# Normed-key attention: the second pair of block turns behind the next unit's first maxima, and other steps at new places in a unit

## The chip, the cores and the metric

One core of a Trainium2 chip runs the whole program. The metric is device microseconds of one execution. TensorE is PE in the profile, VectorE is DVE, ScalarE is ACT, GpSimd is POOL, and SyncE (SP) issues the transfers.

## The reference, cut to what matters

The program is a decoder of four layers with twelve sublayers. The one that the change touches is the fifth, a cross attention with normed keys and queries, four batches, 16 heads of 64, 256 queries and 1601 context rows plus one learned null key:

```python
xn = layer_norm(x, g_norm)
q = xn @ Wq
k, v = jnp.split(ctx @ Wkv, 2, axis=-1)
k = jnp.concatenate([nk, k], axis=2)      # null key first, 1602 keys
v = jnp.concatenate([nv, v], axis=2)
q = l2norm(q) * q_scale
k = l2norm(k) * k_scale
sim = jnp.einsum('bhid,bhjd->bhij', q, k) * SCALE
attn = softmax(sim)
out = jnp.einsum('bhij,bhjd->bhid', attn, v)
return layer_norm(out @ Wout, g_out)
```

All arithmetic is float32.

## The kernel before

`wide_attention` computes this sublayer. The work has two scales.

A *head set* `s` (16 of them: 4 batches times 4) is four heads: keys, queries and values for them are made once. A *unit* `n` (64 of them, 4 per head set) is one pair of heads with one tile of 128 queries against all 1602 keys.

The five engines run their own instruction streams, and every stream is written by walking one list, `plan`. The list is made by a loop over steps `n`; within a step there are seven slots (`t` = 0 to 6). An event that stands earlier in the list is earlier in the queue of every engine that takes part in it.

The events of a unit:

- `s1`: scores against the first 1024 keys, into the two PSUM tiles `ps_s` (one per head `h`); `s2`: against the other 578 keys, into the same tiles, after the exponentials have read them. Both wait for both heads' `exp_done`.
- `max1` (L2932) and `max2` (L2935, L2937): negated row maxima on VectorE. `max2` ends with a small `tensor_tensor` that takes the lesser of the two.
- `exp1`, `exp2` (L2849): exponentials on ScalarE into `probs`, double-buffered by unit. `factor` (L2853) is the correction for the first part, `lower` (L2895) applies it on GpSimd.
- `cross1` and `cross2` (L2687): 32x32 block turns on VectorE of the first 1024 and of the next 512 columns of `probs`, one per head, into `crossed[0]` and `crossed[1]`, which are single buffers: a turn waits until the transfers of the unit before have landed.
- `move` (L2711): four transfers that finish a transpose, `crossed` to `moved` (double-buffered). SP waits for the two turns of the part, and for `pv` of unit `n - 2`.
- `turn` (L2740, L2859): the last 66 keys by TensorE and a ScalarE copy.
- `pv` (L2756): 26 products with the values; first the chunks of part 1 (`cross2`'s), then the turned rest, then part 0 (`cross1`'s). `take` (L2865) copies the result out.

In step `n` of the list stand `s1`, `max1`, `exp1`, `s2`, `max2`, `exp2`, `factor` and `lower` of unit `n + 1`, `turn` and `cross1` of unit `n`, and `pv` and `take` of unit `n - 1`. `cross2` of unit `n + 1` stands at slot 4, behind its `exp2`.

The events of a head set are spread over the four steps from `a = 4s - 5` by slot numbers 0 to 27 (`K_AT`, `V_AT`, `KT_AT`):

- `k` (7 pieces) and `q`: projection on TensorE (L2772, L2781), copied by ScalarE to `raw` (L2821), squared by GpSimd to `sq` (L2882; three buffers, so square `r` waits for sum `r - 3`), summed by VectorE (`sum`, L2912) two slots behind the projection.
- `root`: a VectorE clamp (L2916, a `tensor_scalar` behind a drain), then logarithm and exponential on ScalarE (L2837, L2841). `scale` (L2889): GpSimd multiplies `raw`.
- `v` (7 pieces): projection (L2772), the even ones copied by ScalarE (L2827), the odd ones by VectorE (L2922).
- `kt` (7), `qt`: transposes of the scaled keys and queries (L2794), copied by ScalarE (L2833) and VectorE (L2926). `s1` of a new head set waits for these copies.
- For finished head sets: `invert` on VectorE (L2948 to L2954), `inv` (L2800, L2959) and `wo` (L2807, L2968).

TensorE writes `turn`, `k`, `q`, `v`, `kt`, `qt`, `inv`, `wo` and `pv` into a ring of four PSUM banks in the order of the list. An event waits until the bank of the event four before it (`units[rank - 4]`) has been copied out.

The text below calls the four steps of a head set u0 to u3: u0 is the step `a` (slots 0 to 6), u1 the next (7 to 13), u2 (14 to 20) and u3 (21 to 27). 15 head sets are made while units run; the last four units run with none being made.

Of the kernel before, what the change touches and what calls it, by code (L numbers as in the profile page):

```python
# [2510 lines left out]
def cosine_cross(m, early):  # L2511


    nc = m.nc
    with ExitStack() as ctx:
        place = Place(nc, ctx, "cosine")
        xnT = place.sbuf("xnT", [P, B * T])
        normed_columns(m, early, xnT)
        wide_attention(m, early, xnT)
        norm_rows(m, m.dram["L1_xattn_g_out"])  # L2520


def wide_attention(m, early, xnT):
# [10 lines left out]
    N = 4 * NS  # L2534
# [6 lines left out]
    SLOTS = 7  # L2541
# [3 lines left out]
    def put(step, slot, *events):  # L2545

        for e in events:
            slots.setdefault(SLOTS * step + slot, []).append(e)

    K_AT, V_AT, KT_AT = (0, 1, 2, 4, 5, 7, 8, 9), (10, 12, 14, 15, 18, 21, 25), (16, 17, 19, 20, 22, 23, 24, 26)  # L2550
    for s in range(NS):
        a = 4 * s - 5
        making = [("k", s, u) for u in range(KU)] + [("q", s, 0)]
        for i, e in enumerate(making):
            put(a, K_AT[i], e)
            put(a, K_AT[i] + 2, ("sum",) + e[1:] if e[0] == "k" else ("sum", s, 7))
        put(a, 12, ("root", s, 0))
        for u in range(KU):
            put(a, V_AT[u], ("v", s, u))
        for u in range(8):  # L2560
            put(a, 12 + u, ("scale", s, u))
        for u in range(8):
            put(a, KT_AT[u], ("kt", s, u) if u < KU else ("qt", s, 0))
        if s % 4 == 3 and s // 4 + 2 < B:
            put(a, V_AT[-1], ("load", s // 4 + 2, 0))
        put(a + 10, 6, ("invert", s, 0))
        put(a + 11, 3, ("inv", s, 0))
        put(a + 11, 6, ("wo", s, 0))

    plan = []  # L2570
    for n in range(-5, N + 4):
        ahead = 0 <= n + 1 < N
        if ahead:
            plan += [("s1", n + 1, 0), ("max1", n + 1, 0)]
        for t in range(SLOTS):
            if t == 0:
                plan += slots.get(SLOTS * n, [])
            if t == 1 and 0 <= n < N:
                plan.append(("turn", n, 0))
            if t:  # L2580
                plan += slots.get(SLOTS * n + t, [])
            if ahead:
                plan += {0: [("exp1", n + 1, 0)], 1: [("max1", n + 1, 1)], 2: [("exp1", n + 1, 1)]}.get(t, [])
            if t == 2:
                if 0 <= n < N:
                    plan += [("cross1", n, 0), ("cross1", n, 1), ("move", n, 0)]
                if 0 <= n - 1 < N:
                    plan.append(("pv", n - 1, 0))
                if ahead:
                    plan.append(("s2", n + 1, 0))  # L2590
                if 0 <= n - 1 < N:
                    plan.append(("take", n - 1, 0))
                if ahead:
                    plan += [(kind, n + 1, h) for h in range(2) for kind in ("max2", "exp2", "factor", "lower")]
            if t == 4 and ahead:
                plan += [("cross2", n + 1, 0), ("cross2", n + 1, 1), ("move", n + 1, 1)]

    RING = 4
    by_dve = lambda e: e[0] in ("qt", "inv", "wo") or (e[0] == "v" and e[2] % 2 == 1)
# [2079 lines left out]
```

## Time and profile before

| | |
|---|---|
| runs | 3794.42, 3801.66, 3803.16 us; median 3801.66 |
| the profiled execution's own time | 3797.35 us |
| its span | 3795.6 us, 1.75 us less than its time |
| mean granted TensorE clock | 0.909 |
| busy share of the span | PE 81%, DVE 72%, ACT 49%, POOL 34% |
| the wide attention's units, first `s1` to the end of the last `pv` | 625.9 to 1496.9 us (each head set but the last takes 53.6 or 55.1 us, the first 51.8) |

The profile has one execution. A row of its timeline gives the start, the length, the engine, the line, the operation with its tiles and shapes, how many instructions were merged, and in brackets how long the engine idled before it and what it then waited for. Instructions of one engine overlap by some 0.1 us.

### The profile page before, as it was taken

The page shows a single profiled execution, that of the slowest core. Times are in us where ns is not written, and L with a number is a line of the kernel's source. Part 1 is how long each engine was busy: PE and PEld are TensorE (multiplying, and loading weights), DVE is VectorE, ACT ScalarE, POOL GpSimd, SP SyncE. Part 2 cuts the span into 40 slices and gives each one's busy share as a digit, 9 for nine tenths or more (in the row PEclk, how much of TensorE's full clock was granted, in tenths as well). Part 3 has the DMA queues.
Part 4 walks back from the last instruction along what each step waited for, and adds up shares of the span by engine and source line. Part 5 has one row for each costly group of instructions (what it writes and reads, how often), then busy time and mean ns, then how long its engine had stood idle before and what let it go on. Part 6 is the DMA issues. An engine that isn't in the chain of part 4 may idle for free. (4 is left out here: it accounts for less than half of the span.)

```text
span 3795.6 us, 89447 instructions
## 1 busy us (share of the span) xinstructions
PE 3090.0 (81%) x36918; PEld 2138.9 (56%) x36918; DVE 2721.1 (72%) x4523; ACT 1878.2 (49%) x3378; POOL 1272.3 (34%) x836
## 2 busy tenths in 40 slices
PE   7575897888888885756549668999999996999996
PEld 4554655666666664731123345666666665667774
DVE  5424475788778886369977777888888874777773
ACT  1331344555555553359961234665656663445553
POOL 1102203555555552410021236656656651000000
PEclk9786887999999998788868889999999998999998
DMA  1022402555545554820000212121121111010000
GB/s 41 5 73 86 130 1 66 120 129 116 124 113 123 120 119 104 253 76 1 1 5 2 65 42 61 44 60 35 50 62 33 35 26 45 10 20 20 12 2 12
DMA packets 162431, 231.67 MB, mean 61 GB/s; under 512 B 26642, under 2 KB 101066, under 8 KB 161260
## 3 DMA queue, kind: packets, MB, share of 16 engines
q1 hardware_dynamic: 159020, 219.72, 22.7%
q8 instruction: 295, 4.83, 0.5%
q0 software_dynamic: 3008, 6.23, 0.4%
q14 instruction: 108, 0.88, 0.1%
HBM read 86.63 MB, written 10.94 MB: 26 GB/s over the span
## 5 line engine op out<-in xcount | busy, mean ns | idle before, releaser
L2849 ACT ACTIVATE wide_probs<-wide_ps_s,wide_nm 128x1024 f32<-128x1024 f32 (+1 forms) x256 | 237.2, 927 | 239.3 <-DVE wide_nm L2937 134.4
L2895 POOL TENSOR_TENSOR wide_probs<-wide_probs,wide_factor 128x1024 f32<-128x1024 f32 x128 | 239.8, 1895 | 290.2 <-ACT wide_factor L2853 290.2
L2732 PE MATMUL wide_ps_s<-wide_KQ 64*128 64x512 f32 (+1 forms) x1024 | 221.0, 548 | 85.3 <-ACT wide_probs L2849 72.6
L2383 ACT ACTIVATE narrow_probsT<-narrow_ps 128x512 f32<-128x512 f32 (+1 forms) x448 | 220.0, 580 | 133.6 <-PE narrow_ps L2287 131.2
L4045 POOL TENSOR_TENSOR local_turn<-local_turn 128x1024 f32<-128x1024 f32 x96 | 226.7, 2370 | 157.8 <-DVE local_turn L4103 157.2
L2437 DVE TENSOR_REDUCE narrow_part<-narrow_ps 128x1 f32<-128x512 f32 x384 | 242.2, 684 | 43.9 <-PE narrow_ps L2270 41.3
L3252 DVE TENSOR_TENSOR bonds_strain<-peri_in_moved 128x1568 f32<-128x1568 f32 (+15 forms) x128 | 250.4, 2035 | 0.7 <-PEq L66 0.7
L2270 PE MATMUL narrow_ps<-second_KQ 32*128 32x512 f32 x768 | 241.9, 653 | 1.1 <-ACT second_KQ L2354 1.0
L2687 DVE STREAM_TRANSPOSE wide_crossed<-wide_probs 128x512 f32<-128x512 f32 (+1 forms) x256 | 236.1, 954 | 7.8 <-DMA wide_moved<-wide_crossed 4.0
L3306 PE MATMUL bonds_ps<-bonds_act_of,bonds_out 128*32 128x400 f32 (+15 forms) x1024 | 139.7, 672 | 112.8 <-ACT bonds_act_of L3274 112.7
L2287 PE MATMUL narrow_ps<-narrow_Q,second_KQ 32*128 32x256 f32 (+1 forms) x1664 | 225.4, 391 | 0.0
L2756 PE MATMUL wide_ps<-wide_moved,wide_V 128*64 128x128 f32 x3072 | 195.9, 277 | 27.8 <-DVE wide_V L2922 19.0
L4054 POOL TENSOR_TENSOR local_turn<-local_turn,local_ss 128x1024 f32<-128x1024 f32 x96 | 184.1, 1919 | 84.3 <-ACT local_ss L3989 84.3
L3926 PE MATMUL local_ps<-e_wqkv,local_xs 128*128 128x512 f32 x384 | 192.3, 624 | 5.6 <-DVE local_xs L4077 4.3
L2732 PEld LDWEIGHTS wide_ps_s<-wide_KQ 64*128 64x128 f32 x1024 | 99.8, 192 | 171.9 <-issue 169.3
L2756 PEld LDWEIGHTS wide_ps<-wide_moved,wide_V 128*64 128x64 f32 x3072 | 171.2, 138 | 43.5 <-DVE wide_V L2922 22.3
L2287 PEld LDWEIGHTS narrow_ps<-narrow_Q,second_KQ 32*128 32x128 f32 (+1 forms) x1664 | 173.0, 180 | 24.9 <-DVE narrow_part L2437 6.9
L2932 DVE TENSOR_REDUCE wide_nm<-wide_ps_s 128x1 f32<-128x1024 f32 x128 | 153.7, 1213 | 38.7 <-PE wide_ps_s L2732 38.7
L2882 POOL TENSOR_TENSOR wide_sq<-wide_raw 128x512 f32<-128x512 f32 (+2 forms) x128 | 123.6, 986 | 89.2 <-ACT wide_raw L2821 89.2
L3306 PEld LDWEIGHTS bonds_ps<-bonds_act_of,bonds_out 128*32 128x32 f32 x1024 | 32.3, 123 | 212.8 <-issue 135.7
L4101 DVE TENSOR_TENSOR local_turn<-local_ps,local_table 128x1024 f32<-128x1024 f32 x96 | 117.1, 1220 | 46.2 <-ACT local_sq L3982 45.3
L2309 PE MATMUL narrow_ps_o<-narrow_probsT,narrow_V 128*32 128x256 f32 (+2 forms) x2176 | 142.4, 389 | 3.3 <-ACT narrow_OTx L2389 2.2
(654 smaller groups left out, 8020.1 us busy)
## 6 DMA issues: line engine op xcount, KB each, us to landing
wide_moved<-wide_crossed SPq DMA_DIRECT2D x256, 256.0 KB, 4.7
wide_moved<-wide_crossed SPq DMA_DIRECT2D x256, 128.0 KB, 2.8
moe_w<-in_L_ffn_w SPq DMA_DIRECT2D x62, 512.0 KB, 4.9
local_V<-local_V SPq DMA_DIRECT2D x96, 128.0 KB
e_wqkv<-in_L_ffn_qkv SPq DMA_DIRECT2D x6, 1536.0 KB, 6.6
local_V<-local_V SPq DMA_DIRECT2D x144, 64.0 KB
context_rows<-in_ctx SPq DMA_DIRECT2D x8, 768.0 KB
e_keys<-in_ctx_T SPq DMA_DIRECT2D x6, 800.5 KB, 4.7
```

Source lines behind the costliest of these rows:

```text
L2270: mm = pe.matmul(bank[:, 0:hi - lo], Qh[:, t * P:(t + 1) * P], Kh[:, lo:hi], start=True, stop=True)
L2287: mm = pe.matmul(bank[0:hi - lo, at:at + q1 - q0], KQ_of(s)[part_of(h), lo:hi], Q2[part_of(h), s % RING, q0:q1], start=True, stop=True, sk ...
L2383: act.activation(probsT[0:high, c % PROBS, h, 0:wide], bank[0:high, 0:wide], ACT.Exp).then_inc(t_taken_act.sem, 1)
L2437: dve.tensor_reduce(part[:, s % 2, t, h, piece:piece + 1], bank[:, :], AX.X, ALU.min).then_inc(s_taken.sem, 1)
L2687: dve.transpose(crossed[part][:, :, h, :, :].rearrange("p b (g q) j -> p g b (q j)", q=4), probs[:, n % 2, h, lo * P:hi * P].rearrange("p ...
L2732: mm = pe.matmul(ps_s[h][:, j * BANK:j * BANK + c1 - c0], KQ[rows, s % 2, pair, K + tile * P:K + (tile + 1) * P], KQ[rows, s % 2, pair, c0 ...
L2756: mm = pe.matmul(bank[64 * h:64 * h + 64, 0:P], V[0:high(c), s % 2, c, 128 * pair + 64 * h:128 * pair + 64 * h + 64], src, start=(c == ord ...
L2849: act.activation(probs[:, n % 2, h, lo:hi], ps_s[h][:, 0:hi - lo], ACT.Exp, bias=nm[:, n % 2, h, 2 * half:2 * half + 1], scale=1.0, accum_ ...
L2895: pool.tensor_tensor(v, v, factor[:, n // 4 % 2, j:j + 1].broadcast_to([P, CUT]), ALU.mult).then_inc(lowered[i].sem, 1)
L3252: dve.tensor_tensor(strain[:, i % RING, v, :, :, t0:T], both[:, :, :, j + t0:j + T], both[:, :, :, PAD + t0:PAD + T], ALU.subtract).then_i ...
L3926: mm = pe.matmul(slot[:, j, :], xs[:, b, WIN + u * P:WIN + (u + 1) * P], wqkv[:, i, at + j * BANK:at + (j + 1) * BANK], start=True, stop=True)
L4045: pool.tensor_tensor(turn1[:, n % 2, j, :, :], turn1[:, n % 2, j, :, :], turn2[:, j, :, :], ALU.add)
```

## The change

It moves events in the list; no instruction is added or taken out, and no shape changes.

- `cross2` and `move` of part 1 go from slot 4 of the step before to the head of the unit's own step, behind both `max1` of the next unit. `max1` of head 1 now stands directly behind `max1` of head 0, ahead of slot 0.
- `k`: the third and fourth piece one slot later. `v`: slots 10, 11, 12, 14, 15, 17, 18 in place of 10, 12, 14, 15, 18, 21, 25. `kt`/`qt`: 16, 19, 20, 21, 23, 24, 25, 26 in place of 16, 17, 19, 20, 22, 23, 24, 26.
- `sum`: the first two at slot 3 of u0; three more in u1 directly behind `cross1`; the last three at slot 3 of u1. `root` at slot 10 (slot 3 of u1) in place of 12.

```diff
-    K_AT, V_AT, KT_AT = (0, 1, 2, 4, 5, 7, 8, 9), (10, 12, 14, 15, 18, 21, 25), (16, 17, 19, 20, 22, 23, 24, 26)
+    K_AT, V_AT, KT_AT = (0, 1, 3, 4, 5, 7, 8, 9), (10, 11, 12, 14, 15, 17, 18), (16, 19, 20, 21, 23, 24, 25, 26)
+    SUM_AT = (3, 3, 9, 9, 9, 10, 10, 10)
+    MIDDLE = {9}
+    middle = {}
...
-            put(a, K_AT[i] + 2, ("sum",) + e[1:] if e[0] == "k" else ("sum", s, 7))
-        put(a, 12, ("root", s, 0))
+            summing = ("sum",) + e[1:] if e[0] == "k" else ("sum", s, 7)
+            if SUM_AT[i] in MIDDLE:
+                middle.setdefault(a + SUM_AT[i] // SLOTS, []).append(summing)
+            else:
+                put(a, SUM_AT[i], summing)
+        put(a, 10, ("root", s, 0))
...
         if ahead:
-            plan += [("s1", n + 1, 0), ("max1", n + 1, 0)]
+            plan += [("s1", n + 1, 0), ("max1", n + 1, 0), ("max1", n + 1, 1)]
+        if 0 <= n < N:
+            plan += [("cross2", n, 0), ("cross2", n, 1), ("move", n, 1)]
...
-                plan += {0: [("exp1", n + 1, 0)], 1: [("max1", n + 1, 1)], 2: [("exp1", n + 1, 1)]}.get(t, [])
+                plan += {0: [("exp1", n + 1, 0)], 2: [("exp1", n + 1, 1)]}.get(t, [])
             if t == 2:
                 if 0 <= n < N:
                     plan += [("cross1", n, 0), ("cross1", n, 1), ("move", n, 0)]
+                plan += middle.get(n, [])
...
-            if t == 4 and ahead:
-                plan += [("cross2", n + 1, 0), ("cross2", n + 1, 1), ("move", n + 1, 1)]
```

## Rows read from the trace of the kernel before

**Rows 1.** Windows, one row a step u0 to u3, then what follows: busy, clock, DMA.
```profile
core 0: us, PE busy (x) PEld busy (x) DVE busy (x) ACT busy (x) POOL busy (x), PEclk, DMA share, GB/s
1004.01:1016.59 12.58, 11.81 (x91) 9.32 (x91) 8.50 (x12) 6.19 (x16) 5.26 (x5) 1.00 0.66 169
1016.59:1030.10 13.51, 10.95 (x89) 7.96 (x89) 10.56 (x17) 6.97 (x19) 8.34 (x8) 1.00 0.43 101
1030.10:1042.72 12.62, 11.34 (x99) 8.30 (x99) 11.21 (x15) 6.73 (x19) 8.79 (x8) 1.00 0.60 132
1042.72:1057.58 14.86, 11.43 (x102) 8.39 (x103) 13.39 (x19) 8.15 (x21) 8.06 (x7) 1.00 0.54 135
1057.58:1061.00 3.42, 3.42 (x9) 1.19 (x9) 0.46 (x2) 0.00 (x0) 1.39 (x1) 0.56 0.79 217
```

**Rows 2.** The timeline of TensorE over one head set.
```profile
1012.34 1.30 PE L2732 MATMUL wide_ps_s<-wide_KQ 64*128 64x512 f32 x8
1013.57 2.24 PE L2772 MATMUL wide_ps<-e_wk,e_source 128*128 128x256 f32 x8
1016.59 1.99 PE L2732 MATMUL wide_ps_s<-wide_KQ 64*128 64x512 f32 x8 [0.77 <-ACT wide_probs L2849]
...
1025.89 1.30 PE L2732 MATMUL wide_ps_s<-wide_KQ 64*128 64x512 f32 x8 [1.57 <-ACT wide_probs L2849]
1027.11 1.99 PE L2772 MATMUL wide_ps<-e_wv,e_source 128*128 128x256 f32 x8
...
1048.74 1.09 PE L2756 MATMUL wide_ps<-wide_moved,wide_V 128*64 128x128 f32 x16 [1.35 <-DVE wide_V L2922]
...
1051.80 1.30 PE L2732 MATMUL wide_ps_s<-wide_KQ 64*128 64x512 f32 x8
```

**Rows 3.** TensorE at the end of that head set, and in the last four units.
```profile
1055.78 1.13 PE L2807 MATMUL wide_ps<-e_wo,wide_divided 128*128 128x128 f32 x8 [1.10 <-DVE wide_divided L2959]
1057.58 3.40 PE L2732 MATMUL wide_ps_s<-wide_KQ 64*128 64x512 f32 x8 [0.67 <-issue]
...
1444.26 3.39 PE L2732 MATMUL wide_ps_s<-wide_KQ 64*128 64x512 f32 x8 [2.91 <-ACT wide_probs L2849]
```

**Rows 4.** The timeline of VectorE over the same head set.
```profile
1020.57 0.69 DVE L2912 TENSOR_REDUCE wide_ss<-wide_sq 128x8 f32<-128x512 f32 x1 [2.60 <-POOL wide_sq L2882]
...
1024.62 2.36 DVE L2687 STREAM_TRANSPOSE wide_crossed<-wide_probs 128x1024 f32<-128x1024 f32 x2
...
1029.92 1.29 DVE L2687 STREAM_TRANSPOSE wide_crossed<-wide_probs 128x512 f32<-128x512 f32 x2
1031.31 1.80 DVE L2916 TENSOR_SCALAR wide_ss<-wide_ss 128x64 f32<-128x64 f32 x1
...
1043.92 1.78 DVE L2950 TENSOR_TENSOR wide_total<-wide_total,wide_sums 128x8 f32<-128x8 f32 x1
...
1046.88 1.21 DVE L2932 TENSOR_REDUCE wide_nm<-wide_ps_s 128x1 f32<-128x1024 f32 x1
1048.01 0.67 DVE L2922 COPY wide_V<-wide_ps 128x512 f32<-128x512 f32 x1
```

**Rows 5.** The timeline of GpSimd over the same head set.
```profile
1019.50 3.04 POOL L2882 TENSOR_TENSOR wide_sq<-wide_raw 128x512 f32<-128x512 f32 x3
...
1029.31 3.75 POOL L2895 TENSOR_TENSOR wide_probs<-wide_probs,wide_factor 128x1024 f32<-128x1024 f32 x2 [3.46 <-ACT wide_factor L2853]
...
1041.93 3.75 POOL L2895 TENSOR_TENSOR wide_probs<-wide_probs,wide_factor 128x1024 f32<-128x1024 f32 x2 [3.09 <-ACT wide_factor L2853]
```

**Rows 6.** Single lines over all their calls: ns min/median/max, first and last start.
```profile
L2937 DVE TENSOR_TENSOR wide_nm<-wide_nm x128: 158/159/161, 635.2 to 1478.2; 128x1 f32<-128x1 f32 x128
...
L2916 DVE TENSOR_SCALAR wide_ss<-wide_ss x16: 195/1796/1797, 615.5 to 1407.8; 128x64 f32<-128x64 f32 x16
...
L2950 DVE TENSOR_TENSOR wide_total<-wide_total,wide_sums x16: 166/1778/1780, 717.6 to 1486.0; 128x8 f32<-128x8 f32 x16
```

**Rows 7.** Groups by line and shape, 622 to 1493 us: busy us, mean ns.
```profile
L2849 ACT ACTIVATE wide_probs<-wide_ps_s,wide_nm 128x1024 f32<-128x1024 f32 x128 | 142.9, 1116 | 104.8 <-DVE wide_nm L2932 104.8
```

**Rows 8.** SP's queue: a part 0 (four issues), then from its fourth issue on.
```profile
1052.12 4.15 SPq L2711 DMA_DIRECT2D wide_moved<-wide_crossed  x4
...
1054.61 5.07 SPq L2711 DMA_DIRECT2D wide_moved<-wide_crossed  x5
```

**Rows 9.** Transfers of that fourth issue: KB, us from issue to landing.
```profile
wide_moved<-wide_crossed SPq DMA_DIRECT2D x1, 256.0 KB, 5.1
```

## The prediction

> **What bounds the kernel now.** I read the page first: nothing is saturated over the whole span, and the change touches one stage of some 870 us, so the windows of that stage come next. Cut at the starts of `s1`, one head set is four steps of 12.58, 13.51, 12.62 and 14.86 us, 53.57 together, TensorE is busy in 11.8, 11.0, 11.3 and 11.4 of them, VectorE in 8.5, 10.6, 11.2 and 13.4 [rows 1]. So TensorE bounds u0 almost alone, and u3 is all but full on VectorE. The head sets repeat to 0.1 us, with one exception, the clock, below. That allows a walk through the order of the queues, with the lengths of these rows.
>
> The timeline of TensorE shows what ends each gap. From the start of `s2` to the next `s1` there are 4.25 us (1012.34 to 1016.59) where the maxima and exponentials of both heads decide; work that TensorE has between hides in them [rows 2]. Its gaps sum to about 8 us in a head set: 0.77 at the end of u0; 1.57 ahead of `s2` in u1; 1.35 in u3, where `pv` waits for VectorE's copy of a value piece, because its PSUM bank is that piece's [rows 2]; 1.10 and 0.67 around `wo` at the end of u3 [rows 3]. Times 15 that is 120 us, the most that any order could give back.
>
> VectorE's timeline says where from: in u1 it stands 2.60 us in front of a `sum` whose square GpSimd has not made, ahead of the next `max1` [rows 4]; GpSimd makes it only behind `lower` [rows 5]. Two small VectorE operations are long for another reason. `root`'s clamp runs 1031.31 to 1033.11 and GpSimd's `lower` pair 1029.31 to 1033.06; the L2950 addition runs 1043.92 to 1045.70 and its `lower` pair 1041.93 to 1045.68 [rows 4, 5]. They end with GpSimd's instruction; beside an idle GpSimd the same lines take 0.20 and 0.17 us [rows 6].
>
> The Trainium skill has this as a rule (SBUF — State Buffer, "Who interferes with whom"): a VectorE operation with two SBUF inputs, or one in a two-port mode, and a GpSimd operation lock each other out for a whole instruction. By that rule, the trace agrees (1.8 against 0.2 us).
>
> **The change, step by step.** Times from the step's `s1`. No work is added, so each term is a wait.
>
> u0, gain 0.73. One key projection moves from ahead of `pv` to behind `s2`. A `k` piece takes 1.1 (2.24 for two), a `v` piece 1.0 (1.99 for two), `pv` 3.0 (1048.74 to 1051.80) [rows 2]. TensorE then has 1.9 (`s1`) + 1.1 + 0.2 + 1.0 + 3.0 = 7.2, `s2` at 7.3, and 1.25 + 3 x 1.1 behind it: 11.85. The chain gives 7.3 + 4.25 = 11.55, so TensorE decides: 11.85 against 12.58. VectorE: `max1` twice from 2.0 (1.13 apart, 1046.88 to 1048.01), `cross2` 1.2, `cross1` 2.3 [rows 4] ends at 7.9, before `s2` ends at 8.6: the moved `cross2` is covered here, by 0.7.
>
> u1, gain 0.36. The 2.60 us stall is gone, but three sums at 0.6 now stand between `cross1` and `max2`: 7.8 + 1.8 = 9.6, where `s2` (start 7.65) ends at 8.95. That is 0.6 late. And one thing is new: the squares of pieces 5, 6 and q wait for these sums (three `sq` buffers), so GpSimd runs them, 3.04 us for three [rows 5], from 8.5 to 11.2, across L2937 of head 0 at 10.4. That operation is 0.16 us in all 128 calls [rows 6], never beside GpSimd so far. Its cost lies between nothing and the rest of the square, at most 1.0; it has two SBUF inputs like L2950, so I take the wait to 11.2, 0.65. `s1` comes at 7.65 + 4.25 + 0.6 + 0.65 = 13.15, against 13.51. Behind `max2` stand three sums (1.5), `root` and a value copy. `root` now meets `lower` of head 0 and waits for its end only, near 14.2; `max1` can begin at 14.8, 1.7 into u2, no longer late.
>
> u2, loss 0.83. Piece v3 has moved to slot 0, and its copy on VectorE now stands behind both `max1` and both `cross2`: 2.0 + 2.3 + 1.2 + 0.6 = 6.15. `pv`'s ring bank is the one of v3 (v3, turn, v4, kt0, `pv`), the same tie that costs 1.35 in u3 now. TensorE is through with kt0 at 4.6, stands 1.6, then 6.2 + 3.0 = 9.2 for `s2` and + 4.25 = 13.45, against 12.62.
>
> u3, gain 1.26. Taking `cross2` from ahead of `invert` looks like a gain of 1.3 and is none: the L2950 addition ends with `lower` whenever it starts, so `max1` stays at 4.16 (1046.88 less 1042.72) [rows 4]. But no value copy stands between the two `max1`, and `pv` no longer waits 1.35. `s2` lies between 7.7 (9.08 now, less 1.35) and 9.08; by ScalarE, the two `exp1` of 1.12 [rows 7] with two copies between them end at 8.6, which I take: 0.5. From `s2` to the next `s1` are now 5.78 (1051.80 to 1057.58), as `qt`'s copy stands behind `cross2` on VectorE; without it `wo` decides, at 3.98 (1055.78) plus 0.95: 4.95, a gain of 0.8 [rows 2, 3]. 8.6 + 4.95 = 13.6, against 14.86.
>
> Together -0.73 - 0.36 + 0.83 - 1.26 = -1.52 a head set, times 15 is -23 us.
>
> The last four units have no filler. There VectorE needs 7.8 to the end of `cross1` where `s2` could end at 7.1, so 0.5 to 0.7 more a unit, and the last part 0 leaves a little over 1 us later; less waiting for transfers elsewhere may offset part of it. I take +2, from 0 to +5. The prologue makes the same pieces in nearly the same order: 0, within 1.
>
> The clock: at 1057.58, after 1.10 and 0.67 us of idling around a short `wo`, TensorE is granted 0.56 of full speed over 3.4 us and `s1` takes 3.40 in place of 1.99 [rows 1, 3]; that is the lower level, 1.2 GHz, for nearly all of it. It happens in 4 of the 15 head sets and costs about 1.5 each, the 55.1 against 53.6. After the change the u3 end is denser, but ahead of `s2` in u3 there is a gap of 2.5, and 1.6 in u2; a gap of 2.91 was followed by 3.39 for an `s1` [rows 3]. I put the two against each other at +2, from -6 to +15.
>
> The transfers: SP issues part 0 in 4.15 us, and its fourth transfer (issued 1054.61) lands 5.1 later [rows 8, 9], at 1059.7, 7.6 after `cross1` ended. The four issues of part 1 take 3.4 (1056.27 to 1059.68) beside that traffic [rows 8]. `move` 1 now stands ahead of `move` 0, so SP starts with part 1 at `cross2`'s end, 5.5, and with part 0 at 8.2 to 8.9 in place of 7.9. It lands at 15.8 to 16.5; the next `cross1`, which needs the buffer, starts at 11.85 + 5.5 = 17.3. The margin is 0.8 to 1.5 from u0 to u1, 0.4 to 1.4 from u3 to u0, over 4 elsewhere. I take 0. The `pv` of unit n - 2 is long done when SP asks for it, and the two source loads get more room, as they now stand a step ahead.
>
> -23 + 2 + 2 = -19. On the profiled execution, 3797.35 - 19 = 3778; its time lies 4.3 under the median of the runs, so the median becomes 3801.66 - 19 = 3783 us.
>
> **The rivals.**
>
> 1. The clock takes it back. For: the gap of 2.5 us in u3. Against: it has `pv` right before it, and gaps of 1.57 in u1 leave the clock alone now. If 14 more steps get such a stretch at 1.5: +21, less the 4 that go, 3797 to 3803: no change.
>
> [...]
>
> 2. Transfers become the bound, and the kernel gets slower. If part 1's data hold part 0 back by the whole 3.4 and not by 0.3, part 0 lands 3.1 later. It decides from 1.5 on: 1.6 lost in u1, 1.0 in u0 (which has 0.7 of slack behind `cross1`), 2.6 a head set, +39: -19 + 39 = +20, 3822; half of that effect gives 3802. For: SP's eight issues of a unit take 7.6 of its 13 us [rows 8], and `crossed` is single. Against: the steps move 101 to 169 GB/s and the last window 217 [rows 1], so the rate isn't at its highest.
>
> 3. More gain: L2937 isn't held, and the bank tie in u2 costs less as `root` is earlier: another 0.65 x 15 = 10, 3773.
>
> 4. Only the order changes and the gaps move about with no sum left: 3796 to 3804. It needs the loss of u2 to be over 2 and not 0.83.
>
> **How the numbers follow.** Chances: the forecast 0.50 (its own range 3770 to 3796), rival 3 0.10, rival 1 and 4 together 0.24, rival 2 0.16. The range from 3765 to 3812 leaves out about 0.1 on either side: below, a u2 that loses nothing; above, the full rival 2. 0.3% is 11.4 us, about what a measurement can tell from no change: faster means under 3790. The forecast lies there in 8 of 10: 0.40, with rival 3 0.50, and a part of rivals 1 and 4 makes it 0.56; slower 0.17; same 0.27.
>
> **What would show it.** Steps of 11.9, 13.1, 13.5 and 13.6 in the windows. No wait of VectorE for `sq` in u1; L2937 over 0.16 in one call of eight; L2916 well under 1.8. `pv` in u2 waiting 1.6 for L2922, and in u3 not. `s1` of a new head set right behind `wo`. Wrong would make it: `cross1` or `pv` waiting for transfers, more than 15 stretches at the low clock, or a stall of ScalarE behind `root` that holds v0's bank.

## The result, and the profile after

The changed kernel takes 3773.55 us, median of nine runs (3763.66 to 3788.43), against 3801.66 before, median of nine (3787.13 to 3806.7). The ratio is 0.9931 with a 95% interval of 0.9913 to 0.9948: faster by 0.7%. The forecast was 3783. The two profiled executions, 3797.35 and 3777.22 us, lie 20.1 apart, where the sum gave 19. The medians lie 28 apart; the profile of before is 4.3 under its median and that of after 3.7 above its own. All medians and ratios here leave out one execution of the last experiment, which took 4209.14 us at a granted clock of 0.70.

The windows of one head set after, cut at the starts of `s1`, u0 to u3; columns as in [rows 1].

```profile
1360.95:1372.69 11.74, 11.74 (x93) 9.24 (x92) 9.11 (x13) 5.79 (x15) 5.09 (x5) 1.00 0.54 124
1372.69:1385.78 13.09, 11.74 (x95) 8.58 (x94) 11.05 (x17) 7.38 (x18) 9.25 (x9) 1.00 0.62 142
1385.78:1399.36 13.58, 11.33 (x98) 8.21 (x98) 10.84 (x16) 7.22 (x20) 8.75 (x8) 1.00 0.53 127
1399.36:1413.45 14.09, 11.72 (x102) 9.25 (x102) 12.81 (x16) 7.66 (x20) 7.77 (x7) 0.88 0.40 85
```

The first three steps are the same in nearly every head set; u3 is 13.64 where the granted clock stays full and up to 14.74 where it doesn't, as here (0.88). A clean head set is 11.74 + 13.09 + 13.58 + 13.64 = 52.05 us, against 53.57 [rows 1].

TensorE after: the gaps at the end of u1, in u2 and in u3, what ends them, and the `wo` of u3 (L2815).

```profile
1385.77 1.99 PE L2740 MATMUL wide_ps_s<-wide_KQ 64*128 64x512 f32 x8 [1.34 <-ACT wide_probs L2857]
...
1392.11 1.09 PE L2764 MATMUL wide_ps<-wide_moved,wide_V 128*64 128x128 f32 x16 [1.68 <-DVE wide_V L2930]
...
1407.94 1.30 PE L2740 MATMUL wide_ps_s<-wide_KQ 64*128 64x512 f32 x8 [2.37 <-ACT wide_probs L2857]
...
1411.93 1.58 PE L2815 MATMUL wide_ps<-e_wo,wide_divided 128*128 128x128 f32 x8
```

Against [rows 2] the wait of `pv` for a value copy is still there, but it has moved from u3 to u2: 1.68 now, 1.35 then. In front of `s2` of u3 stand 2.37 us. The `wo` behind it takes 1.58 in this head set, whose u3 has a granted clock of 0.88, and 1.13 in [rows 3].

VectorE after: L2945 is the small `tensor_tensor` of `max2`, L2924 the clamp of `root`, L2930 value copies, L2956 to L2962 `invert`, L2940 `max1`.

```profile
1383.02 0.84 DVE L2945 TENSOR_TENSOR wide_nm<-wide_nm 128x1 f32<-128x1 f32 x1
...
1386.36 0.56 DVE L2924 TENSOR_SCALAR wide_ss<-wide_ss 128x64 f32<-128x64 f32 x1
1386.85 0.68 DVE L2930 COPY wide_V<-wide_ps 128x512 f32<-128x512 f32 x1
1387.76 2.35 DVE L2940 TENSOR_REDUCE wide_nm<-wide_ps_s 128x1 f32<-128x1024 f32 x2 [0.24 <-PE wide_ps_s L2740]
...
1391.25 0.65 DVE L2930 COPY wide_V<-wide_ps 128x512 f32<-128x512 f32 x1
...
1398.85 1.62 DVE L2956 TENSOR_TENSOR wide_total<-wide_sums,wide_factor 128x8 f32<-128x8 f32 x1
...
1400.55 1.78 DVE L2958 TENSOR_TENSOR wide_total<-wide_total,wide_sums 128x8 f32<-128x8 f32 x1
```

GpSimd after, over the same time: squares, `lower` (L2903), then `lower` of u2's unit.

```profile
1381.23 2.60 POOL L2890 TENSOR_TENSOR wide_sq<-wide_raw 128x512 f32<-128x512 f32 x3 [2.69 <-DVE wide_ss L2920]
1384.98 3.74 POOL L2903 TENSOR_TENSOR wide_probs<-wide_probs,wide_factor 128x1024 f32<-128x1024 f32 x2 [1.15 <-ACT wide_factor L2861]
...
1398.56 3.75 POOL L2903 TENSOR_TENSOR wide_probs<-wide_probs,wide_factor 128x1024 f32<-128x1024 f32 x2 [4.83 <-ACT wide_factor L2861]
```

Read the two together. The three squares, which now wait for the sums, end at 1383.83, and the L2945 that starts at 1383.02 ends at 1383.86, 0.84 long where its kind is 0.16 [rows 6]. The clamp starts in the first half of a `lower` pair and ends at 1386.92, when that half ends (1384.98 + 3.74 / 2 = 1386.85), 0.56 long and no more 1.80 [rows 4]. L2958 ends at 1402.33 and its `lower` pair at 1402.31.

The 15 head sets that are made while units run take 788.6 us from the first `s1` (624.8) to that of the last head set (1413.4), against 808.2 before: -19.6. From there to the last `pv` it is 67.8 against 62.8: +5.0. That is -14.6 for the stage. The first `s1` comes 1.1 earlier, and what lies behind the stage is 4.5 shorter without any change to it. So 5.6 of the span's -20.2 lie outside the stage, and no run shows them to be the change's: the first `s1` comes anywhere from 605.6 to 627.9 us in the nine traces of this text.

### The profile page after: what moved, and what is told of

Read it like the earlier page. It is cut to its first block and busy times, and to the rows that moved or that the text cites. A ratio compares the mean times of both kernels' runs of the same rounds, so it can differ in the third digit from the quotient of the medians.

```text
span 3775.4 us, 89447 instructions
## 1 busy us (share of the span) xinstructions
PE 3089.4 (82%) x36918; PEld 2152.9 (57%) x36918; DVE 2721.4 (72%) x4523; ACT 1877.9 (50%) x3378; POOL 1271.7 (34%) x836
## 5 line engine op out<-in xcount | busy, mean ns | idle before, releaser
L2903 POOL TENSOR_TENSOR wide_probs<-wide_probs,wide_factor 128x1024 f32<-128x1024 f32 x128 | 239.8, 1895 | 282.7 <-ACT wide_factor L2861 282.7
L2940 DVE TENSOR_REDUCE wide_nm<-wide_ps_s 128x1 f32<-128x1024 f32 x128 | 150.6, 1217 | 70.8 <-PE wide_ps_s L2740 70.8
```

The source lines that it names most:

```text
L2903: pool.tensor_tensor(v, v, factor[:, n // 4 % 2, j:j + 1].broadcast_to([P, CUT]), ALU.mult).then_inc(lowered[i].sem, 1)
```

## The experiments

Each run is set against the kernel before on the same chip, and two runs may be from two chips, so the ratios compare them better than the medians do. The four steps are read from one trace each and given for a head set at the full clock.

| | us, median | ratio (95%) | u0 | u1 | u2 | u3 | sum |
|---|---|---|---|---|---|---|---|
| before | 3801.66 | 1 | 12.58 | 13.51 | 12.62 | 14.86 | 53.6 |
| the whole change | 3773.55 | 0.9931 (0.9913 to 0.9948) | 11.74 | 13.09 | 13.58 | 13.64 | 52.05 |
| turns alone | 3804.98 | 1.0015 (0.9991 to 1.0040) | 12.58 | 14.38 | 11.83 | 14.25 | 53.0 |
| slots alone | 3737.85 | 0.9847 (0.9812 to 0.9882) | 11.74 | 11.90 | 12.12 | 14.38 | 50.1 |
| six `sq` | 3771.16 | 0.9910 (0.9879 to 0.9942) | 11.74 | 12.41 | 13.58 | 13.64 | 51.4 |
| v3 early | 3751.61 | 0.9872 (0.9842 to 0.9902) | 11.74 | 13.09 | 11.83 | 13.64 | 50.3 |
| slots, `cross2` at 5 | 3735.60 | 0.9829 (0.9801 to 0.9857) | 11.74 | 11.90 | 12.12 | 13.64 | 49.4 |
| the same, `invert` in u0 | 3698.95 | 0.9733 (0.9708 to 0.9759) | 11.74 | 11.90 | 12.12 | 11.48 | 47.2 |
| the whole change, `invert` in u0 | 3731.32 | 0.9830 (0.9801 to 0.9859) | 11.74 | 13.09 | 13.58 | 11.49 | 49.9 |

**The two halves of the change.** Turns alone is the kernel before with only these lines:

```diff
-            plan += [("s1", n + 1, 0), ("max1", n + 1, 0)]
+            plan += [("s1", n + 1, 0), ("max1", n + 1, 0), ("max1", n + 1, 1)]
+        if 0 <= n < N:
+            plan += [("cross2", n, 0), ("cross2", n, 1), ("move", n, 1)]
...
-            if t == 4 and ahead:
-                plan += [("cross2", n + 1, 0), ("cross2", n + 1, 1), ("move", n + 1, 1)]
```

> Only the move of cross2, its transfers and max1 of head 1; the old slots and sums. Theory A (each step is a sum of queue waits, walked): the sum that waits for GpSimd still stands ahead of max1 in u1, and now the turns stand behind it too, so u1 grows to 14.6 us; in u3 pv's bank is that of v5, whose copy now stands behind both max1 and both cross2, so s2 comes at 11.4 and u3 is 16.3. u0 12.6, u2 12.6: 56.1 against 53.6, slower by 38 us, about 3840 us. Theory B (the turns' new place carries the gain, the slots only make room): faster than before, at most 3790 us.

Slots alone is the changed kernel with those lines put back.

> Only the new slots and sums; cross2 stays at slot 4 of the step before and max1 of head 1 at slot 1. Theory A: u0 11.75; u1 12.1, as max2 is no longer late by the turns; u2 12.0, as v3 is copied between the two max1 and pv doesn't wait; u3 14.4, as qt's copy again stands behind cross2. 50.3 a head set against 52.1 with the whole change: about 3750 us, faster than the whole change by 26. Theory B: no gain without the turns' move, 3795 to 3805 us.

Both theories miss on the first. Turns alone is no different from before, neither 38 us slower nor 10 faster. Its u1 did grow, to 14.38, but at the full clock u3 didn't. Its timelines of VectorE and GpSimd at the end of u2 say why.

```profile
1023.03 0.17 DVE L2948 TENSOR_TENSOR wide_total<-wide_sums,wide_factor 128x8 f32<-128x8 f32 x1
1023.27 0.17 DVE L2950 TENSOR_TENSOR wide_total<-wide_total,wide_sums 128x8 f32<-128x8 f32 x1
...
1023.79 1.69 DVE L2954 COPY wide_inverse<-wide_total 128x512 f32<-128x512 f32 x1
1026.06 2.36 DVE L2932 TENSOR_REDUCE wide_nm<-wide_ps_s 128x1 f32<-128x1024 f32 x2 [0.58 <-PE wide_ps_s L2732]
```
```profile
1023.28 3.95 POOL L2895 TENSOR_TENSOR wide_probs<-wide_probs,wide_factor 128x1024 f32<-128x1024 f32 x2 [3.09 <-ACT wide_factor L2853]
```

Nothing stands between `max2` and `invert` here, so both additions have started before `lower` does and take 0.17 us each. The copy behind them takes 1.69 beside `lower`, but it ends at 1025.48, before VectorE could go on anyway: `max1` waits for `s1` (1024.07) and starts at 1026.06, 2.0 after it and not 4.16. The walk through the queues behind the expectation had taken the 4.16 for fixed. In 8 of 14 head sets the low clock makes u3 15.9 to 16.8, so that the 15 head sets take 808.4 us, as before (808.2).

On the second half theory A holds: forecast 50.3 and about 3750, measured 50.1 and 3738. The slots and sums alone carry more than the whole gain; on top of them `cross2`'s new place costs 1.2 in u1 and 1.5 in u2 and gives 0.7 in u3, a loss of 1.9 a head set. (On the old slots it gave 0.5 at the full clock, and the low clock took that back.)

**The L2945 that meets a square.** The whole change with

```diff
-        sq = place.sbuf("sq", [P, 3, BANK])
+        sq = place.sbuf("sq", [P, 6, BANK])
```

and the waits and indices to match (square `r` then waits for sum `r - 6`).

> The whole change, with six buffers for the squares in place of three, so that GpSimd doesn't wait for the sums and is done before max2. Theory A: L2945 is 0.16 us in all 128 calls, u1 falls from 13.09 to 12.4, 10 us in all, about 3763 us. Rival (the long L2945 is hidden or only a record): u1 stays 13.1 and the time 3773.

The line over all its calls, in the whole change and with six buffers:

```profile
L2945 DVE TENSOR_TENSOR wide_nm<-wide_nm x128: 158/160/841, 635.1 to 1461.1; 128x1 f32<-128x1 f32 x128
```
```profile
L2945 DVE TENSOR_TENSOR wide_nm<-wide_nm x128: 158/159/163, 634.4 to 1445.6; 128x1 f32<-128x1 f32 x128
```

The maximum falls from 841 to 163 ns and u1 from 13.09 to 12.41 (expected 12.4); no other step moves. The record is a real wait. The whole time can't show it: the intervals of the two ratios overlap, and the 10 us are no more than the runs of one kernel differ by.

**The bank tie in u2.** The whole change with the fourth value piece one slot earlier:

```diff
-(10, 11, 12, 14, 15, 17, 18)
+(10, 11, 12, 13, 15, 17, 18)
```

> The whole change, with the fourth value piece at slot 13 (end of u1) in place of 14, so that its bank is copied out before pv of u2 needs it. Theory A: the wait of pv for L2930 (1.7 us) goes, s2 of u2 comes at 7.7 in place of 9.34, u2 falls from 13.6 to 11.9, 25 us in all, about 3748 us. Rival (transfers are the next bound): with a shorter u2, pv or cross1 of u3 waits for wide_moved, and less than half of it comes through, 3762 or more.

u2 falls by 1.75, from 13.58 to 11.83, and the ratio from 0.9931 to 0.9872, which is 22 us; the two intervals don't overlap. The tie was the loss of u2. The rival is seen too, but small; TensorE's waits for transfers between 673 and 1385 us (us in total, times, longest), and the row of u3 in one head set:

```profile
PE wide_ps L2764 <- DMA wide_moved<-wide_crossed: 1.8, 3, 0.8
```
```profile
867.32 1.97 PE L2764 MATMUL wide_ps<-wide_moved,wide_V 128*64 128x128 f32 x32 [0.76 <-DMA wide_moved<-wide_crossed]
```

1.8 us in 15 head sets, and the `s2` behind it waits for ScalarE anyway, so u3 stays 13.64. In the whole change there is no such wait from 677 to 1413 us.

**What holds `s1` of a new head set.** Slots alone, with `cross2` behind slot 5's events in place of slot 4's:

```diff
-            if t == 4 and ahead:
+            if t == 5 and ahead:
                 plan += [("cross2", n + 1, 0), ("cross2", n + 1, 1), ("move", n + 1, 1)]
```

> The new slots alone (as in the run with slots alone), with cross2 and its transfers at the end of slot 5 of the step before in place of slot 4, so that qt's copy in u3 stands ahead of the turns. Theory A: s1 of a new head set comes behind wo, 4.95 after s2 in place of 5.78; u3 falls from 14.38 to 13.6, the other steps stay: 12 us less, about 3726 us. Rival (something else holds s1 there, as kt's copies on ScalarE): u3 stays 14.4, 3738 us.

u3 falls from 14.38 to 13.64, as expected, and nothing else moves: `qt`'s copy behind the turns was what held `s1`. In the whole time that is lost in the noise, 3735.6 against 3737.9, with ratios of 0.9829 and 0.9847 whose intervals overlap.

**What holds `max1` in u3.** The same, with

```diff
-        put(a + 10, 6, ("invert", s, 0))
+        middle.setdefault(a + 8, []).append(("invert", s, 0))
```

so that `invert` stands directly behind `cross1` of u0, where GpSimd is idle but for the end of a square (at 967.30 in the head set below).

> The same, with invert directly behind cross1 of u0 in place of slot 6 of u2, so that none of its operations meets lower. Theory A (the 4.16 us of max1 in u3 are the end of GpSimd's lower, not VectorE's own work): max1 starts at 2.0 in u3, s2 at 6.5, u3 is 11.5 in place of 13.6; u0 keeps 11.74, as VectorE is idle there; 32 us less than with cross2 at slot 5, about 3694 us. Rival (the four operations are slow by themselves): VectorE is late for max2 of u0 by 3, u0 grows by what u3 loses, 3726 us.

Its VectorE in u0 and u3:

```profile
967.05 0.27 DVE L2956 TENSOR_TENSOR wide_total<-wide_sums,wide_factor 128x8 f32<-128x8 f32 x1
967.39 0.17 DVE L2958 TENSOR_TENSOR wide_total<-wide_total,wide_sums 128x8 f32<-128x8 f32 x1
967.63 0.20 DVE L2960 RECIPROCAL wide_total<-wide_total 128x8 f32<-128x8 f32 x1
967.91 0.43 DVE L2962 COPY wide_inverse<-wide_total 128x512 f32<-128x512 f32 x1
969.21 0.76 DVE L2943 TENSOR_REDUCE wide_nm<-wide_ps_s 128x1 f32<-128x578 f32 x1 [0.87 <-PE wide_ps_s L2740]
```
```profile
998.23 2.36 DVE L2940 TENSOR_REDUCE wide_nm<-wide_ps_s 128x1 f32<-128x1024 f32 x2 [1.19 <-PE wide_ps_s L2740]
```

The four operations take 0.27, 0.17, 0.20 and 0.43 us, and VectorE still waits 0.87 for `s2` behind them, so they cost u0 nothing. `max1` of u3 starts 2.0 after `s1` (996.24), u3 is 11.48, 2.2 less. The head set is 47.2 us and the kernel 3699 (expected 3694), ratio 0.9733: this is the fastest version, 2% faster than the change under study.

**The same on the whole change,** whose steps then leave the transfers less time.

> The whole change, with invert directly behind cross1 of u0. Theory A: u3 falls from 13.64 to 11.5, u0 grows by 0.35 as cross2 and invert no longer both fit ahead of max2: 27 us less than the whole change, about 3746 us. Rival (part 1's transfers ahead of part 0's): with u3 at 11.5, part 0 lands too late for cross1 of u0, a wait for wide_moved of 0.5 to 2 us in each head set stands in the trace, and less than 15 us comes through, 3760.

u3 falls to 11.49 and u0 keeps 11.74; the expected 0.35 in u0 didn't come. No wait for `wide_moved` stands between 663 and 1362 us. The median is 3731.3, 15 less than expected. By the ratios, 0.9830 against 0.9931, it takes 1.0% or some 38 us less than the whole change, where 27 were expected, and in the two traces the 15 head sets take 750.2 against 788.6, also 38 less. Of these, 30 are the 2.15 in each of 14 u3, and some 7 what the low clock had added there: the granted clock now stays full in all 14.

## Why the prediction was right, and where it wasn't

The forecast for the span was -19, all of it in the stage, and -20.2 came. The stage gave only 14.6 of it, and 5.6 came from outside, so that the total fits so well is partly luck. The 28 between the medians hold another 8.0 by which the two profiled executions lie differently to their medians. Step by step:

- **u0, gain 0.73.** Measured 0.84: TensorE is busy for all of the 11.74. Right.
- **u1, gain 0.36.** Measured 0.42. Both new costs are there: `max2` starts behind three sums, and L2945 waits for the square, 0.68 (0.65 forecast), in 15 of its 128 calls. Six buffers took this second one away, and nothing else. The stall of 2.60 [rows 4] is gone; from 677 to 1413 us VectorE has no wait for `sq` left.
- **u2, loss 0.83.** Measured 0.96, with `pv` waiting 1.68 (forecast 1.6). Right; v3 early shows it as the cause.
- **u3, gain 1.26.** Measured 1.22 at the full clock: `s2` at 8.60 and 5.04 from there to `s1`, where the sum had 8.6 and 4.95 (13.55, taken as 13.6). `max1` still stood at 4.16. The step's reason was put too widely, though: "the L2950 addition ends with `lower` whenever it starts". It does so when it starts inside `lower`, which the value copy put in between sees to. In turns alone, without that copy, the additions got there first and cost nothing. My expectation there was 35 us off mostly for this reason: of the 3.1 us a head set by which it was too long at the full clock, 2.05 are in u3. Another 0.8 are in u2, where the clamp of `root` ended 1.15 us after `s1` in place of 3.0, as `cross2` no longer stood ahead of it; no run separates that.
- **The last four units, +2, from 0 to +5.** Measured +5.0, the step that was most mis-sized. The walk charged VectorE's order; what grew are the waits for transfers. TensorE's waits there (us in total, times, longest), before and after:

```profile
PE wide_ps L2756 <- DMA wide_moved<-wide_crossed: 8.8, 3, 5.0
```
```profile
PE wide_ps L2764 <- DMA wide_moved<-wide_crossed: 13.3, 5, 5.2
```

TensorE after, in the last four units:

```profile
1418.17 1.97 PE L2764 MATMUL wide_ps<-wide_moved,wide_V 128*64 128x128 f32 x32 [1.16 <-DMA wide_moved<-wide_crossed]
...
1428.75 1.97 PE L2764 MATMUL wide_ps<-wide_moved,wide_V 128*64 128x128 f32 x32 [0.87 <-DMA wide_moved<-wide_crossed]
...
1441.24 3.68 PE L2764 MATMUL wide_ps<-wide_moved,wide_V 128*64 128x128 f32 x32 [2.75 <-DMA wide_moved<-wide_crossed]
1450.14 3.56 PE L2740 MATMUL wide_ps_s<-wide_KQ 64*128 64x512 f32 x8 [2.95 <-ACT wide_probs L2857]
```

Five waits for part 0 stand here where there were three, 4.5 us more in all. The third is followed by products at half the clock (3.68 for what takes 1.97), so that this unit takes 15.2 us; the next `s1` is slow too (3.56 for 1.99), but two of them were so before. The loss goes with the turns' new place: from the last head set's `s1` on, the five kernels that have it take 64.7 to 67.8 us (turns alone 66.6), and the four that don't 62.8 to 64.0. That it is part 1's place ahead of part 0 in SP's queue is likely and not shown.

- **The clock, +2, from -6 to +15.** Before, the low clock added 6.4 us in four u0, 1.5 to 1.7 each; after, 7.2 in eleven u3, so +0.8. It moved to where the new gap of 2.37 lies. Rival 1 was right that most u3 would pay, and wrong on the price, 0.66 in the mean and not 1.5. With `invert` out of the way that gap is 0.21, and in none of the 14 u3 does the granted clock fall.
- **Fifteen times the head set, -23.** The first head set has other steps and gained nothing (52.2 us against 51.8), so the gain of 1.52 comes 14 times, 21.3 us. With the clock's 0.8, the first set's 0.4 and 0.5 in two u0 that take longer (12.08 and 11.97), that is the -19.6.
- **The transfers, 0.** Right for the 15 head sets. Rival 2 doesn't hold even at a u3 of 11.49. SP's eight issues of a unit take 6.65 us in a row (from 1366.56) where the walk had 7.6, and a transfer of part 0 lands 4.6 us after its issue (median; 4.7 before), so part 1's data, now ahead of it, don't hold it back.
- **Rivals 3 and 4** didn't come: L2945 is held, and the gaps do not cancel.

The four errors of the head set (-0.11, -0.06, +0.13, +0.04) happen to cancel, so 52.05 was met to the digit; single steps were met to about 0.13. What the prediction never asked is whether each part is worth making: the turns' move, which names the change, takes 1.9 us a head set away from what the slots and sums give.

The Trainium skill's lock rule (SBUF — State Buffer, "Who interferes with whom") decided two terms. By that rule, the traces agree: L2945 at 0.84 beside a square and 0.16 without, additions of 0.17 ahead of `lower` and 1.78 inside it. Its other clause, that the one that starts first keeps the shared ports and the other waits, is just what the walk of turns alone left out.

## What to carry to other kernels

In an order written by hand, walk each queue in turn, with the measured lengths, and look at three things above all: what stands ahead of each engine's next critical operation, which consumer frees the bank that the next producer needs, and which small VectorE operation meets a GpSimd one. In this kernel a small VectorE operation with its operands in SBUF was best placed where GpSimd is idle: four of them cost 2.2 us in one place and nothing in another. And take a change apart before keeping it: one half gained 1.5%, and the other took more than half of that back.

## What the runs showed of the hardware that was not expected

The clamp of `root`, which starts while GpSimd runs the first of two `lower` operations back to back, gets in between them: it ended with the first (0.56 us, the median of its 16 calls), and the pair took no longer for it (3.74 us). The prediction had counted on this. What was new is the other side, that `lower` pays when it comes second. In turns alone, where VectorE's operations were under way when the pair began, the pair took 3.95 us in place of 3.75: of the 128 `lower` operations 14 took 2.07 us there, where in the kernel before none took over 1.90. That `invert`'s operations are the reason is inferred from their order alone.

Behind the gap of 2.37 us in u3 the granted clock fell in 11 of 14 head sets (0.88 over the u3 shown, so for a part of it at the lower level, 1.2 GHz), at a mean price of 0.66 us. Behind the gaps of 1.34 us at the end of u1 and 1.68 in u2 of the same kernel it fell in none of the 14. The length of the gap alone doesn't settle it: the three u3 that kept the full clock have the same gap, and in the kernel before it fell in four head sets behind 1.10 and 0.67 us around a short `wo` [rows 3].
